# Token attention: two batches loaded once, three banks for rows and three for columns, and another order after it

**Trace summary.** How to read it: one execution, slowest core, us unless ns; L and a number is a source line. 1 busy time by engine, 2 the same in 40 slices (tenths; PEclk the granted TensorE clock), 3 DMA queues, 4 the chain that set the end, 5 groups by cost and what they waited for, 6 DMA issues and landing times.

```text
span 162.6 us, 2581 instructions; the slowest of 8 cores (159.9 to 162.6 us)
## 1 busy us (share of the span) xinstructions
PE 140.9 (87%) x946; PEld 96.7 (59%) x946; DVE 116.7 (72%) x203; ACT 93.1 (57%) x200; POOL 94.3 (58%) x58
## 2 busy tenths in 40 slices
PE   0436899899989998999999959999898997999991
PEld 0204464444222486688778758787686897988440
DVE  0559877884968998965389947384759978888721
ACT  3444569986666935896988772946963133212300
POOL 8039999999585495999699769998013030000000
PEclk9999999999999999999999978999999999999999
DMA  5998999920034299939575899778600000000011
GB/s 166 223 225 175 162 295 324 318 69 6 0 103 155 40 310 262 300 102 276 200 238 167 250 274 304 260 175 341 198 0 0 2 4 0 0 4 0 0 65 65
DMA packets 5788, 24.62 MB, mean 151 GB/s; under 512 B 784, under 2 KB 912, under 8 KB 4112
## 3 DMA queue, kind: packets, MB, share of 16 engines
q1 hardware_dynamic: 5488, 23.94, 50.3%
q10 hardware_dynamic: 288, 0.52, 1.5%
HBM read 22.36 MB, written 0.52 MB: 141 GB/s over the span
## 4 chain that ended last, share of the span: by engine, by line
PE 50%; DVE 16%; ACT 10%; issue 8%; POOL 7%; DMA 5%; SPq 1%; POOLq 1%; DVEq 0%
DMA qk_thrice<-in_qk_thrice 5%; PE act_ring L957 5%; PE proj L1126 4%; PE proj L1127 4%; PE proj L941 4%; POOL rstd L387 3%; ACT exps L469 3%; PE act_ring L1142 3%; PE act_ring L1143 3%; POOL w_lo L392 3%; PE proj L1012 3%; PE tok_out L967 2%; PE tok_den L1068 2%; PE tok_out L1068 2%; PE tok_out L1076 2%
## 5 line engine op out<-in xcount | busy, mean ns | idle before, releaser
L643 DVE TENSOR_REDUCE tok_den<-proj 128x1 f32<-128x512 f32 x32 | 20.5, 692 | 7.4 <-PE proj L941 7.3
L392 POOL TENSOR_TENSOR w_lo<-w_raw,w_hi 128x2048 fp32r<-128x2048 f32 x5 | 23.0, 4623 | 3.5 <-ACT w_hi L483 3.5
L469 ACT ACTIVATE exps<-act_ring 128x512 f32<-128x512 f32 x32 | 18.5, 597 | 9.5 <-PE act_ring L957 9.0
L941 PE MATMUL proj<-qk_parts 96*128 96x512 f32 x32 | 13.1, 511 | 8.9 <-DVE qk_parts L814 6.4
L1126 PE MATMUL proj<-x_hi,ternary 128*128 128x128 f16 (+1 forms) x144 | 19.9, 231 | 0.9 <-DVE x_lo L782 0.8
L1127 PE MATMUL proj<-x_lo,ternary 128*128 128x128 f16 (+1 forms) x144 | 19.9, 231 | 0.0
L1012 PE MATMUL proj<-w_hi,x_hi 128*128 128x512 f32 x44 | 18.2, 414 | 1.2 <-issue 0.7
L1014 PE MATMUL proj<-w_hi,x_lo 128*128 128x512 f32 x44 | 17.4, 395 | 0.0
L1013 PE MATMUL proj<-w_lo,x_hi 128*128 128x512 f32 x44 | 17.3, 394 | 0.0
L957 PE MATMUL act_ring<-qk_parts 98*128 98x512 f32 x32 | 15.5, 512 | 1.1 <-ACT exps L469 0.5
L387 POOL TENSOR_TENSOR rstd<-var,minus_half 128x1 f32<-128x1 f32 x4 | 6.9, 1728 | 16.2 <-DVE var L665 16.2
(11 more groups left out here) (149 smaller groups left out, 318.1 us busy)
## 6 DMA issues: line engine op xcount, KB each, us to landing
w_raw<-in_w_attn SPq DMA_DIRECT2D x10, 1024.0 KB, 6.2
ffn_raw<-in_w_ffn SPq DMA_DIRECT2D x2, 1024.0 KB, 10.5
ffn_raw<-in_w_ffn SPq DMA_DIRECT2D x4, 512.0 KB, 13.5
qk_thrice<-in_qk_thrice SPq DMA_DIRECT2D x4, 384.0 KB, 8.1
ffn_raw<-in_w_ffn SPq DMA_DIRECT2D x2, 768.0 KB, 12.2
ffn_late<-in_w_ffn SPq DMA_DIRECT2D x1, 1024.0 KB, 7.3
ffn_late<-in_w_ffn SPq DMA_DIRECT2D x2, 512.0 KB, 8.6
ffn_late<-in_w_ffn SPq DMA_DIRECT2D x1, 768.0 KB, 4.1
```

The source lines that it names most:

```text
L392: nc.gpsimd.tensor_tensor(w_lo[s][:, :], w_raw[s][:, :], w_hi[s][:, :].bitcast(FP32), ALU.subtract).then_inc(w_split[j], 1)
L469: nc.scalar.activation(exp_tile(m, i)[:, :], bank[:, :], ACT.Exp, scale=TOK_SCALE).then_inc(ring_read, 1)
L643: ins = nc.vector.reduce_max(row_max[:, m, 2 * half + i:2 * half + i + 1], PB[2 * half + i][:, :], AX.X)
L941: ins = nc.tensor.matmul(PB[t][:, :], QK[g][0:PARTS, 0, b, t * P:(t + 1) * P], QK[g][0:PARTS, 1, b, :], start=True, stop=True)
```

**Old kernel.**

- median of 3 runs: 163.51 us (162.97 to 164.81)
- the profiled execution: 164.38 us
- span of its slowest core (of 159.9 to 162.6): 162.6 us
- TensorE matmul busy: 140.9 us (87%)
- VectorE busy: 116.7 us (72%)
- GpSimd busy: 94.3 us (58%)
- ScalarE busy: 93.1 us (57%)
- DMA: 24.62 MB, mean 151 GB/s
- longest entry of the chain that ended last: PE 50% of the span, DVE 16%, ACT 10%

**Computes.**

```python
q, k, v = jnp.split(x, 3, axis=1)                       # 32 channels each, 512 positions
weight = softmax(einsum('bct,bcs->bts', q * s, k * s), axis=-1)   # s = 32 ** -0.25
h = einsum('bts,bcs->bct', weight, v)                   # (64, 32, 512)
# from here on: 32 tokens of width 512
h = h + attn(layernorm(h))   # 16 heads, 4 KV heads of 128; rms norm, rotary, causal; Wq, Wk, Wv, Wo
n = layernorm(h)
x1, x2 = n @ quantize(w1).T, n @ quantize(w2).T         # 512 -> 1408
h = h + (sigmoid(x1) * x2) @ quantize(w3).T
# quantize(w) = clip(round(w / (mean|w| + 1e-8)), -1, 1)
```

**Modification.** At the start, the first two batches are loaded once (32 partitions) in place of three times, and their high and low parts are written to the three thirds of the stack by ScalarE and VectorE; GpSimd no longer makes the low parts of batch 1. The rows of scores go through three banks, one matmul at a time, and the columns through three. The steps of `weigh` and `total` take other places in TensorE's list. The exponentials of batch 7 are summed by VectorE, and GpSimd's step for the first layer norm comes after all its sums. In a projection, all high-by-high products come first, then low x, then low weights, with the waits for the low parts put ahead of those. `weigh_values(0)`, the output projection's last low weights, the clips and the gates take other places.

```diff
+ONCE = 2
+PLACED = (4, 4, 2, 2)
...
+VECTOR_SUMS = (7,)
+W_QUARTERS = {2: (0,), 3: (1,), 4: (2,), 5: (3, 4), 6: (5, 6)}
...
+        ROWS, TOKEN = [PB[0], PB[2], PB[3]], ACTB + [PB[1]]
...
-            return dst, thrice[rows, b, of, :], dst.bitcast(FP32)
+            if b < ONCE:
+
+                return dst, once[:, b, of, :], QK[0][0:CH, of, b, :].bitcast(FP32)
+            return dst, thrice[rows, b - ONCE, of, :], dst.bitcast(FP32)
+
+        def second_high(b, of):
+
+            third = 1 + of
+            return QK[0][third * CH:(third + 1) * CH, of, b, :], once[:, b, of, :]
...
-            for b in range(GB):
-                sp.dma_start(thrice[:, b, :, :], thrice_in[b]).then_inc(thrice_loaded[b], DMA)
-                if b == 0:
-                    sp.dma_start(raw[:, :, :], qk_in).then_inc(qk_loaded, DMA)
-                    sp.dma_start(ident[:, :], ident_in).then_inc(ident_loaded, DMA)
+            for b in range(ONCE):
+                sp.dma_start(once[:, b, :, :], once_in[b]).then_inc(batch_loaded[b], DMA)
+            sp.dma_start(raw[:, :, :], qk_in).then_inc(qk_loaded, DMA)
+            sp.dma_start(ident[:, :], ident_in).then_inc(ident_loaded, DMA)
+            for b in range(ONCE, GB):
+                sp.dma_start(thrice[:, b - ONCE, :, :], thrice_in[b - ONCE]).then_inc(batch_loaded[b], DMA)
...
-            for g in range(NG):
-                nc.gpsimd.memset(QK[g][PARTS:CONTRACT, 1, :, :].bitcast(FP32), 1.0).then_inc(const_set, 1)
-            pool.wait_ge(const_set, NG)
-            lows_of(1)
+            nc.gpsimd.memset(QK[0][PARTS:CONTRACT, 1, :, :].bitcast(FP32), 1.0).then_inc(const_set, 1)
+            pool.wait_ge(const_set, 1)
             split_low()
             pool.wait_ge(k_low, 1)
+            nc.gpsimd.memset(QK[1][PARTS:CONTRACT, 1, :, :].bitcast(FP32), 1.0).then_inc(const_set, 1)
+            pool.wait_ge(const_set, NG)
             lows_of(3)
             pool.wait_ge(ones_set, 2)
             for m in range(M):
-                for i in range(1, SUMMED[m // GB]):
-                    if (m, i) == (M - 1, 2):
-                        inv_std(0)
-                    sum_exps(m, i)
+                if m not in VECTOR_SUMS:
+                    for i in range(1, SUMMED[m // GB]):
+                        sum_exps(m, i)
+            inv_std(0)
             w_low(2)
             inv_std(1)
             add_rope(0, 0)
...
-            for b in range(GB):
-                act.wait_ge(thrice_loaded[b], DMA)
-                if b == 0:
-                    nc.scalar.copy(QK[0][0:PARTS, 0, b, :], thrice[:, b, 0, :]).then_inc(qk_rounded, 1)
-
-                    act.wait_ge(qk_loaded, DMA)
-                    nc.scalar.copy(high[:, :, :].bitcast(F32R), raw[:, :, :]).then_inc(qk_high, 1)
-                    act.wait_ge(qk_high, 1)
-                    put(act, 0, 0, high)
-                    put(act, 0, 1, high)
-                else:
-                    nc.scalar.copy(QK[0][0:PARTS, :, b, :], thrice[:, b, :, :]).then_inc(qk_rounded, 1)
+            def round_batch(b):
+                act.wait_ge(batch_loaded[b], DMA)
+                nc.scalar.copy(QK[0][0:PARTS, :, b, :], thrice[:, b - ONCE, :, :]).then_inc(qk_rounded, 1)
+
+            act.wait_ge(batch_loaded[0], DMA)
+            nc.scalar.copy(QK[0][0:CH, 0, 0, :], once[:, 0, 0, :]).then_inc(qk_rounded, 1)
+            nc.scalar.copy(*second_high(0, 1)).then_inc(parts_done[0], 1)
+            act.wait_ge(batch_loaded[1], DMA)
+            nc.scalar.copy(QK[0][0:CH, :, 1, :], once[:, 1, :, :]).then_inc(qk_rounded, 1)
+            for of in range(2):
+                nc.scalar.copy(*second_high(1, of)).then_inc(parts_done[1], 1)
+            act.wait_ge(qk_loaded, DMA)
+            nc.scalar.copy(high[:, :, :].bitcast(F32R), raw[:, :, :]).then_inc(qk_high, 1)
+            act.wait_ge(qk_high, 1)
+            put(act, 0, 0, high)
+            put(act, 0, 1, high)
+            round_batch(2)
             take_max(0)
             for m in range(M):
                 for i in range(NT):
                     exps(m, i)
+                    if (m, i) == (0, 1):
+                        round_batch(3)
                     if i == 2:
-                        if 2 <= m < M:
-                            w_high_quarter((m - 2) // KD, (m - 2) % KD)
+                        for q in W_QUARTERS.get(m, ()):
+                            w_high_quarter(q // KD, q % KD)
                         if m + 1 < M:
                             take_max(m + 1)
-            w_high_quarter(1, 2)
             w_high_quarter(1, 3)
...
             def maxima(m):
-                for half in range(2):
-                    dve.wait_ge(rows_full, 2 * m + half + 1)
-                    for i in range(2):
-                        ins = nc.vector.reduce_max(row_max[:, m, 2 * half + i:2 * half + i + 1], PB[2 * half + i][:, :], AX.X)
-                    ins.then_inc(rows_read, 1)
-                dve.wait_ge(rows_read, 2 * m + 2)
+                for t in range(NT):
+                    n = NT * m + t
+                    dve.wait_ge(rows_full, n + 1)
+                    nc.vector.reduce_max(row_max[:, m, t:t + 1], ROWS[n % len(ROWS)][:, :], AX.X).then_inc(rows_read, 1)
+                dve.wait_ge(rows_read, NT * (m + 1))
                 link(nc.vector.tensor_scalar(max_hl[:, m, :, 0], row_max[:, m, :], -1.0, None, ALU.mult))
                 nc.vector.scalar_tensor_tensor(max_hl[:, m, :, 1], row_max[:, m, :], -1.0, max_hl[:, m, :, 0].bitcast(FP32),
                                                ALU.mult, ALU.subtract).then_inc(max_split, 1)
-            def finish_tokens(g):
...
+            def finish_tokens(g):
                 dve.wait_ge(weighed, g + 1)
+                flat = den_t[:, :, :].rearrange("p k c -> p (k c)")
                 nc.vector.tensor_tensor(h1[g][:, :], tok_out[g][:, :], flat, ALU.mult).then_inc(h1_done, 1)
                 dve.wait_ge(h1_done, g + 1)
+
+            def sum_last(m):
+
+                before = exp_tile(m, 0)
+                for i in range(1, SUMMED[m // GB]):
+                    dve.wait_ge(ring_read, ring["col", m, i] + 1)
+                    ins = nc.vector.tensor_tensor(SUM[m][:, :], before[:, :], exp_tile(m, i)[:, :], ALU.add)
+                    before = SUM[m]
+                    if i < SUMMED[m // GB] - 1:
+                        link(ins)
+                ins.then_inc(last_summed, 1)
...
-            dve.wait_ge(thrice_loaded[0], DMA)
-            nc.vector.tensor_copy(QK[0][0:PARTS, 1, 0, :], thrice[:, 0, 1, :]).then_inc(k_rounded, 1)
+            dve.wait_ge(batch_loaded[0], DMA)
+            nc.vector.tensor_copy(QK[0][0:CH, 1, 0, :], once[:, 0, 1, :]).then_inc(k_rounded, 1)
+            nc.vector.tensor_copy(*second_high(0, 0)).then_inc(parts_done[0], 1)
             dve.wait_ge(k_rounded, 1)
             nc.vector.tensor_tensor(*low_part(0, 1), ALU.subtract).then_inc(parts_done[0], 1)
             dve.wait_ge(qk_rounded, 1)
             nc.vector.tensor_tensor(*low_part(0, 0), ALU.subtract).then_inc(parts_done[0], 1)
+            dve.wait_ge(qk_rounded, 2)
+            for of in range(2):
+                nc.vector.tensor_tensor(*low_part(1, of), ALU.subtract).then_inc(parts_done[1], 1)
             for m in range(M):
                 maxima(m)
-                if m == 0:
+                if m == 1:
                     dve.wait_ge(qk_rounded, 3)
                     for of in range(2):
                         nc.vector.tensor_tensor(*low_part(2, of), ALU.subtract).then_inc(parts_done[2], 1)
-            w_low(0)
-            finish_tokens(0)
-            normalise(0, h1[0][:, :], 1.0)
-
             dve.wait_ge(const_loaded, 3 * DMA)
             nc.vector.scalar_tensor_tensor(tables[:, :, :], norm_w, 1.0, tables[:, :, :], ALU.add, ALU.mult
                                            ).then_inc(tables_set, 1)
             dve.wait_ge(tables_set, 1)
+            take_totals(0)
+            finish_tokens(0)
+            normalise(0, h1[0][:, :], 1.0)
             apply_norm(0, h1[0][:, :], xn[:, :], xn_done)
+            sum_last(7)
+            w_low(0)
             w_low(1)
             x_low(0)
+            take_totals(1)
             finish_tokens(1)
             normalise(1, h1[1][:, :], 1.0)
             w_low(3)
...
+            project(1, 4)
             finish_probs(0)
-            project(1, 4)
             context_tops(0)
             for b in range(GB):
...
             hidden_low(0)
+            x2_low(1)
             clip(0, 2)
-            x2_low(1)
             clip(1, 2)
             gate(1)
             hidden_low(1)
             clip(1, 3)
             gate(2)
             hidden_low(2)
+            gate(3)
             invert_gamma(2)
+            hidden_low(3)
             clip(2, 0)
-            gate(3)
-            hidden_low(3)
+            gate(4)
             clip(2, 1)
+            hidden_low(4)
             clip(2, 2)
             clip(2, 3)
```

(163 more changed lines are left out.)

**Forecast.** No engine was taken to bound the whole kernel; the change acts mostly where TensorE's in-order list waits. From 163.5 us, 5.5 us for earlier projections and 1 us behind them gave 157.0 us, range 153.5 to 160.5 us.

**After the run.** Change in run time: -5.3%.

The changed kernel took 155.55 us (median of 4 runs) against 163.7 us before: a ratio of 0.9467 (95% interval 0.9421 to 0.9513), so 8.7 us of 163.7 by the ratio. Three of the runs lie between 155.04 and 155.72 us; the fourth, with one half of the chip at a lower granted clock, counts in the median but not in the ratio.

What follows compares the result with a forecast made beforehand.

Steps and rivals of the forecast that it cites:

- the first half's: Up to the projections: an earlier start and a shorter token stage were to bring the projections 5 to 6 us forward.
- the second half's: Behind the start of the projections: new places of value weighing, the output's low weights and gates save perhaps 1 us.
- The start: Start of the kernel: TensorE's first columns begin at about 12 us in place of 15.43 us, 3.4 us gained.
- The token stage: Batches 4 to 7: three banks and spread weighing steps let the last exponential end near 43 us, 7 to 8 earlier.
- the head start: The 3.4 us by which the first columns were to begin earlier, counted towards the earlier last exponential.
- The hand-over: Before the projections: VectorE's sum and two low weight chunks put x's low part at about 50 us; projections 5-6 us earlier.
- The rest: Behind the hand-over: same work, TensorE or VectorE full; new places of value weighing, low weights and gates save perhaps 1 us.
- The rival: Hand-over: VectorE delays x's low part past 55 us, projections stall, TensorE's clock drops; about 165.5 us; slower by over 1%: 0.02.

**Why the prediction held, and which of its steps missed.**

The time fell from 163.7 to 155.55 us; 157.0 us had been forecast, with a range of 153.5 to 160.5 us. The direction and the range held. Of the terms, the first half's was slightly too large and the second half's far too small.

The main cause is that TensorE waits less (on the slowest core it is not busy for 15.2 us, where it was not for 21.7 us), at two places of nearly equal weight. The larger is the reworked token stage, a third bank for the columns and one weighing step per batch in TensorE's list: with banks, list and weight quarters put back alone the kernel took 160.25 us, a ratio to the kernel before of 0.9741 (interval 0.9708 to 0.9773) where the full change has 0.9467, so 4.5 us of the 8.7 us. With the order of everything behind the projections put back alone it took 160.02 us (0.9722, interval 0.9683 to 0.9761, 4.2 us); the intervals of the two overlap. With the alternating products of a projection put back alone it took 158.42 us (2.3 us), with the loads and parts of the start 157.14 us (1.5 us).

They sum to 12.5 us, more than the whole, since each was taken out of a kernel in which the others stand. Three reasons can be read. With the alternating products, the kernel before waited only 0.34 us for its first projection, where the low parts were ready; put back now, they cost 2.3 us. With the token stage put back, the low part of x comes at 55.2 us, later than the 53.6 us of the kernel before, since VectorE now sums batch 7 and makes two low weight chunks (1.4 and 4.5 us) behind the stage. And a part put back alone brings a wait of TensorE of 1.8 us or more, behind which the granted clock falls on some cores: on four of eight with the token stage (1.0 us for such a core), on four with the alternating products (1.5 us) and on five with the order behind the projections (1.5 us). How the rest of the excess divides is open. With VectorE's and GpSimd's lists at the hand-over put back alone it took 156.4 us, no difference clear of the intervals.

- **The start, forecast: columns at about 12 us, 3.4 us gained.** They begin at 12.6 us on the profiled core, 2.8 us earlier, and the first cast of a turned maximum comes 3.5 us earlier in the median. It was said of the start alone, and held. But at the fifth cast 2.2 us are left. Two things stand between. In both kernels matmuls of 512 columns follow each other at 0.43 us there and at 0.23 to 0.24 us later, and the rate does not change 3 us earlier with the earlier start: between 20.5 and 23.9 us on the eight cores before, between 19.1 and 23.4 us after. That is not the whole, as core 7, where it changes at 19.1 us, needs only 0.3 us less from the first cast to the fifth than core 3, where it changes at 23.3 us. And on six of eight cores ScalarE now waits 0.36 to 0.56 us for the load of the first weights, which the kernel before does not. No run separates the two, so their shares are not shown.
- **The token stage, forecast: last exponential near 43 us, 7 to 8 us earlier.** It ends at 45.1 us on this core, 5.5 us earlier. The stage gave back 1.7 us between the fifth and the eighth cast and 1.8 us behind it. These 3.5 us are close to what was forecast for it, most of the 5.5 us read from its waits less 1 us. The step that failed is that the head start would be kept whole: of 3.4 us, 2.0 us were left at the fifth cast on this core. Unforecast was the clock: with two banks for the columns alone put back (158.33 us), four cores of the profiled execution fell to a granted clock near 0.50 in the stage and ended 3 us behind the others.
- **The hand-over, forecast: low part of x at about 50 us, projections 5 to 6 us earlier.** It comes at 51.1 us on this core and at 50.4 us in the median. The projections start 4.9 us earlier, and the second low part of x comes 4.3 us earlier. The mechanism, VectorE's list of sum and two low weight chunks, was right; the size was up to 1 us too large. The high products that run ahead had no price of their own in the forecast. With the alternating products put back alone the kernel lost 2.3 us: TensorE then idles for 1.9 us or more on every core, which costs 0.9 us, and on the four cores whose granted clock is 0.50 behind it 1.5 us more.
- **The rest, forecast: behind the hand-over TensorE or VectorE is full, and the new places of value weighing, low weights and gates give perhaps 1 us.** This is the step that missed most. From the second low part of x to the end the median core gained 3.8 us, and with the tail put back alone the kernel took 160.02 us. TensorE was not full: it waited 5.3 us behind the token stage before and 2.2 us after. Behind the largest of these waits, 1.8 us ahead of the value weighing, three of eight cores had a granted clock of 0.66 from 95 to 100 us; it cost them 1.6 us each, and they were the slowest three, which set the time. Four high products of the last projection now stand in that wait.
- **The rival, forecast: the low part of x past 55 us, every projection stalled in its middle, TensorE at its lower clock, 165.5 us.** That place in time was reached with the token stage put back (55.2 us). The stall and the fall of the clock came, but at the first projection alone (1.8 us) and on four of eight cores (1.0 us); the kernel took 160.25 us.

The Trainium skill, "TensorE: Matmul & The Clock Gate", Part 1, says that TensorE's clock has two rates, 1.2 and 2.4 GHz, chosen by how busy it has been. The traces agree on the two levels: inside falls, windows of 2 or 3 us show 0.50. They agree in part on the cause: behind the value weighing before the change, and with the tail, the alternating products or the token stage put back, the window of 3 us ahead of the fall, read on one core of each, shows TensorE busy for 1.1 to 1.2 us; but with the banks put back it was busy for 1.85 of the 2 us in which its clock fell in the token stage.

One point stays open: why, of cores with the same wait, some lose their clock and others don't. Core 3 and core 7 before have the same 1.15 us of work in 92 to 95 us, and only core 7's clock fell. With the alternating products put back all eight cores wait, and four fall.

**What to carry to other kernels.**

A wait of TensorE can be priced twice: by its length, and by the slower matmuls that can follow it on some cores; since the slowest core sets the time, read the granted clock of every core around each wait above a microsecond. Work that needs only ready inputs (here the high products) is worth most inside such a wait. Of an earlier start keep only what the next full engine and the next load pass on, and count waits in a stage before calling it full. Parts put back one at a time can sum to more than the whole (12.5 us for 8.7 here).

**What the runs showed of the hardware.**

- GpSimd's power of 128 x 1 took 0.56 us with VectorE idle (at 44.34 us) and 2.61 us beside VectorE's low weights (at 55.65 us; those end at 57.84 us, the power at 58.26 us). The Trainium skill, "SBUF — State Buffer", section "SBUF: two separate sides", says that a VectorE operation with two SBUF inputs and a GpSimd operation that reads SBUF exclude each other for a whole instruction. This agrees with it.
- A load of 32 partitions (128 KB) landed 2.5 us after its issue, where the same batch on 96 partitions (384 KB) took 3.6 us, the first load of the kernel in both cases.
- The granted clock is shown as 1.00 from 15 to 20 us on core 5 of the changed kernel, though its matmuls follow at 0.43 us. On core 3 matmuls follow at the same 0.43 us from 20.7 to 22.8 us, and there the record shows 0.59 (20 to 24 us). The mean clock of cores 3 and 6 is 0.978 for such a stretch, and their spans (152.5 and 152.8 us) do not stand out. At the beginning of a kernel the spacing of matmuls has to be read too.
